# Attention and mixture of experts on eight cores: another order of loads, key sums and first attention steps, and biases loaded instead of spread by a matmul

## The chip, the cores and the metric

The kernel runs on all 8 cores of one Trainium2 chip, each with one image of the batch and without talking to the others. The metric is the device time of the slowest core in microseconds (us); a profiled execution also shows each core's span, from its first instruction to its last. In the rows PE is TensorE, PEld its weight loads, DVE VectorE, ACT ScalarE, POOL GpSimd and SP SyncE. A "q" behind an engine is its sequencer, which also issues DMAs. L12 is line 12 of the kernel.

## The reference, cut to what matters

```python
# conv attention, per image (C = 256 channels, L = 1024 tokens, 8 heads of 32)
xn = (x - mean_c(x)) / sqrt(var_c(x) + 1e-6)
Q, K = elu(heads(wq @ xn + bq)) + 1, elu(heads(wk @ xn + bk)) + 1
V = heads(wv @ xn + bv) / L
KV = einsum('bhld,bhlv->bhdv', K, V)
Z = 1 / (einsum('bhld,bhd->bhl', Q, K.sum(tokens)) + 1e-6)
x = x + wo @ (einsum('bhld,bhdv,bhl->bhlv', Q, KV, Z) * L) + bo
# mixture, per token (t = tokens of x, n = layernorm_c(t), E = 8 experts)
g = softmax(n @ W_gate + b_gate) - 0.25 * sigmoid(n @ W_thr + b_thr)
w = max(g, 0) / sum(max(g, 0))
t = t + sum_e w[e] * (n @ W_exp[e] + b_exp[e])
```

## The kernel before, in words

A core's 1024 tokens are 8 tiles of 128, taken in 4 pairs. Each engine runs a hand-written list of steps in a fixed order; semaphores are the only link between engines, so a step that waits holds all that stands behind it on its engine. The tiles live in SBUF from the start; nothing is streamed but the loads and the eight stores.

**Loads.** SyncE issues them in the order in which they stand: key weights, image pair 0 (`x_in`, channels by tokens, for the projections), tokens of pair 0 (`x_tok`, tokens by channels, for statistics and residual), image pairs 1, 2, 3, tokens 1, query weights, tokens 2, the wide biases `b_og`, tokens 3, then the later weights and four groups of expert weights `we_raw`. The key and query biases come as one row of 2 KB through ScalarE's queue.

**First stage, keys.** After a warm-up TensorE projects the keys of pair 0 with raw weights, forms the weight means (L959), spreads the bias row over 128 partitions by a 128 by 512 product (`spread_biases`, L952), and from pair 1 on uses the centred weights `k_w` that VectorE writes (L642). VectorE takes statistics of each pair's tokens (`input_stats`, L658 and L661), scales the keys in PSUM (`keys_out`, L684) and maps them after ScalarE's exponential (`keys_exp` L499, `keys_map` L689). GpSimd makes the reciprocal deviations; ScalarE writes the normalised tokens `n1` of pairs 0 to 2 (`normalise`, L492), GpSimd those of pair 3 (L328).

**Second stage, sums.** `add_keys(p)` (L993) accumulates normalised tokens by keys over all tiles in two banks, one for each half c of the channels, half 1 ahead of half 0 in each pair. Half 1 holds a column of ones, so that its last row is the key sum. ScalarE copies both banks to `xk` (`products_out`, L513), `sum_keys` (L999) picks the row out, `form_kv` (L1006) multiplies by the value weights, VectorE masks (`mask_kv`, L740), `form_mix` (L1015) multiplies by the output weights. The queries of pairs 2 and 3 are projected in single tiles between these (L931).

**First attention.** VectorE multiplies the queries of pair 0 by the key sum (`dot_queries(0)`, L708), sums, inverts, scales them (L722 to L733); TensorE turns them (`turn_queries`, L1030). ScalarE copies the mix (`mix_out`, L518), rounds an expert piece (`experts_high(6)`, L481) and copies the turned queries (`queries_out(0)`, L524), in this order. `attend(0)` needs both copies. The residual, turning of the tokens (L1057), the gate and the experts follow.

**Expert rounds.** For each tile TensorE runs the products with the experts' weights split in a rounded part and a rest (`we_hi`, `we_lo`; fp32r, one pass), turns the stacked gate weights `w_stack` (L1112, L1115, a transpose of 96 columns against a 128 by 128 identity) and multiplies them by the expert biases (L1124). ScalarE rounds the eight pieces of the weights (L481), VectorE takes the rest of pieces 0 and 2 (L652), GpSimd of the others (L347). The high part of piece 0 waits for the load of group 0, and so on.

Of the kernel before, what the change touches and what calls it, by code (L numbers as in the profile page):

```python
# [7 lines left out]
F32R = mybir.dt.float32r  # L8
# [27 lines left out]
B_COLS = 2 * C  # L36
B_ROW = P - 1
# [29 lines left out]
def build(nc, x_cm, x_tm, wk, wq, wv, wv_last, wo, b_rows, b_wide, w_gated, b_exp, out):  # L67
    ctx = ExitStack()
    with ctx:
# [13 lines left out]
        ones = sb("ones", [P, P])  # L83
# [4 lines left out]
        neg_half = sb("neg_half", [P, 8])  # L88
        cen_n = sb("cen_n", [P, P])
# [11 lines left out]
        b_o, b_g = b_og[:, 0:C], b_og[:, C:C + E + 1]  # L101
# [96 lines left out]
        ld_wv, ld_wo, ld_b, ld_be = (sem(n) for n in ("ld_wv", "ld_wo", "ld_b", "ld_be"))  # L198
        ld_og = sem("ld_og")
# [5 lines left out]
        const_set, ones_set, pad_set = sem("const_set"), sem("ones_set"), sem("pad_set")  # L205
        varied_set, n1_gp = sem("varied_set"), sem("n1_gp")
        w_pair_set, w_mean_done, w_set_in = sem("w_pair_set"), sem("w_mean_done"), sem("w_set_in")
        wo_mean, wo_set, bo_mean_set = sem("wo_mean"), sem("wo_set"), sem("bo_mean_set")
        bias_spread, bias_set = sem("bias_spread"), sem("bias_set")
# [37 lines left out]
        def _(sp):  # L247
# [6 lines left out]
            def load_experts(g):  # L254
                at = GROUPS[g]
# [16 lines left out]
            sp.dma_start(b_og[:, :], b_wide).then_inc(ld_og, 16)  # L272
# [7 lines left out]
            load_experts(2)  # L280
            load_experts(3)
# [8 lines left out]
        def _(gp):  # L290
            gp.iota(varied[:, :], [[30011, P]], base=0x3F800000, channel_multiplier=34567).then_inc(varied_set, 1)
            gp.memset(b_pad[0:B_ROW, :], 0.0).then_inc(pad_set, 1)
# [20 lines left out]
            gp.wait_ge(const_set, ROW_CONSTS)  # L313

# [22 lines left out]
            def add_bias(p):  # L337
                if p == 0:
                    gp.wait_ge(ld_og, 16)
# [86 lines left out]
            scale_input(0)  # L426
            scale_input(1)
# [7 lines left out]
            experts_low(3)  # L435
            experts_low(4)
            dot_queries(1)
# [817 lines left out]
```

## Time and profile before

| | us |
|---|---|
| time, median of 3 runs | 94.47 |
| time, all runs | 93.58, 94.47, 104.58 |
| profiled execution, its own time | 93.76 |
| its span on the slowest core (core 1) | 91.9 |
| spans of the eight cores | 89.9 to 91.9 |
| TensorE busy on core 1 | 86.8 (94%) |
| VectorE, GpSimd, ScalarE busy | 69.8, 62.0, 44.2 |

The profiled execution has 1.9 us outside the span. Busy shares are averages over stages with different limits, and a matmul's end is modelled, so the starts of successive matmuls tell more of TensorE than its busy time does.

### The profile page before, as it was taken

To read this page: it belongs to the slowest core of one execution; us is meant where nothing else is said; L and a number is where in the kernel's file an instruction comes from. 1 tells how busy PE (TensorE), PEld (TensorE's weight loads), DVE (VectorE), ACT (ScalarE), POOL (GpSimd) and SP (SyncE) were. 2 spreads that over 40 slices of the span, in tenths; PEclk is the share of its full clock that TensorE was granted. 3 is DMA by queue.
4 is the path that set the end of the run, shared out by engine and by line. 5 is a ranking of instruction groups with operands and counts; after the bars stand their busy time and mean duration, and the time that the engine had idled before them with its cause. 6 is when DMAs were issued, how large, how long until landed. Compare 5 with 4: busy or idle time off the path is not lost.

```text
span 91.9 us, 1713 instructions; the slowest of 8 cores (89.9 to 91.9 us)
## 1 busy us (share of the span) xinstructions
PE 86.8 (94%) x472; PEld 75.0 (82%) x472; DVE 69.8 (76%) x229; ACT 44.2 (48%) x131; POOL 62.0 (67%) x125
## 2 busy tenths in 40 slices
PE   6996999999999999999999999999999999999940
PEld 6983888888788888898888898898899899888840
DVE  1116788999859699899797997895885975989860
ACT  4100746779976767541545355246266156353100
POOL 6600638999999999530689998689838549458600
PEclk9999999999999999999999999999999999999997
DMA  1769999896000000000000101002001001001021
GB/s 31 218 149 307 292 305 312 252 325 254 10 7 0 0 0 0 0 4 0 7 0 0 57 0 56 4 0 64 0 0 57 0 0 57 0 0 57 7 61 57
DMA packets 4379, 6.78 MB, mean 74 GB/s; under 512 B 433, under 2 KB 1809, under 8 KB 4370
## 3 DMA queue, kind: packets, MB, share of 16 engines
q1 hardware_dynamic: 4368, 6.67, 23.4%
q8 instruction: 4, 0.07, 0.3%
q14 instruction: 5, 0.04, 0.2%
q10 hardware_dynamic: 2, 0.00, 0.0%
HBM read 5.62 MB, written 1.05 MB: 73 GB/s over the span
## 4 chain that ended last, share of the span: by engine, by line
PE 72%; DVE 8%; DMA 7%; ACT 5%; issue 2%; SPq 1%; DVEq 0%
PE bank L931 63%; DMA x_in<-in_x_cm 7%; ACT we_hi L481 3%; DVE bank L684 2%; DVE acc_last L865 2%; PE bank L1030 2%; PE bank L1057 2%; ACT q_e L503 1%; PE bank L1124 1%; PE bank L1006 1%; PE bank L1015 1%; ACT wo_c L461 1%; DVE bank L696 1%; PE bank L1112 1%; PE bank L999 1%
## 5 line engine op out<-in xcount | busy, mean ns | idle before, releaser
L931 PE MATMUL bank<-we_hi,n_hi 128*128 128x512 f32 (+2 forms) x82 | 22.8, 359 | 0.0
L931 PE MATMUL bank<-we_hi,n_lo 128*128 128x512 f32 (+2 forms) x82 | 21.8, 347 | 0.0
L931 PE MATMUL bank<-we_lo,n_hi 128*128 128x512 f32 (+2 forms) x82 | 21.6, 345 | 0.0
L931 PEld LDWEIGHTS bank<-we_lo,n_hi 128*128 128x128 f32 x82 | 14.2, 188 | 2.1
L931 PEld LDWEIGHTS bank<-we_hi,n_lo 128*128 128x128 f32 x82 | 14.1, 188 | 2.1
L813 DVE SCALAR_TENSOR_TENSOR acc<-bank,w_scale,acc 128x256 f32<-128x256 f32 x28 | 13.5, 481 | 0.8 <-PE bank L931 0.4
L931 PEld LDWEIGHTS bank<-we_hi,n_hi 128*128 128x128 f32 x82 | 13.2, 189 | 1.0
L534 ACT ACTIVATE square<-x 128x256 f32<-128x256 f32 x8 | 3.4, 419 | 12.0 <-DVE x L750 12.0
L347 POOL TENSOR_TENSOR we_lo<-we_raw,we_hi 128x512 fp32r<-128x512 f32 (+1 forms) x6 | 8.9, 1510 | 0.1
L397 POOL TENSOR_TENSOR triple<-bias_sum,x_in 128x256 f32<-128x256 f32 x7 | 5.2, 737 | 5.3 <-ACT x_in L572 5.2
L539 ACT ACTIVATE n_hi<-bank 128x256 fp32r<-128x256 f32 x8 | 3.1, 386 | 9.7 <-PE bank L1057 9.7
L931 PE MATMUL bank<-q_w,x_in 128*128 128x256 f32 x32 | 7.7, 379 | 0.0
L993 PE MATMUL bank<-k_o,n 128*128 128x256 f32 x32 | 7.2, 379 | 0.0
L993 PEld LDWEIGHTS bank<-k_o,n 128*128 128x128 f32 x32 | 6.1, 190 | 0.8
L931 PEld LDWEIGHTS bank<-q_w,x_in 128*128 128x128 f32 x32 | 5.9, 190 | 0.7
L931 PEld LDWEIGHTS bank<-k_w,x_in 128*128 128x128 f32 x24 | 4.5, 190 | 2.1 <-issue 1.5
L931 PE MATMUL bank<-k_w,x_in 128*128 128x256 f32 x24 | 5.4, 382 | 0.7 <-DMA x_in<-in_x_cm 0.7
L385 POOL TENSOR_TENSOR pair_sum<-x_in 128x256 f32<-128x256 f32 x7 | 5.1, 735 | 1.2 <-ACT x_in L555 1.2
L402 POOL TENSOR_TENSOR y<-acc,triple 128x256 f32<-128x256 f32 x7 | 5.2, 736 | 1.0
L317 POOL TENSOR_SCALAR var<-stats 128x2 f32<-128x2 f32 x4 | 0.8, 211 | 7.2 <-DVE stats L661 7.0
L391 POOL TENSOR_TENSOR bias_sum<-pair_sum,x_in 128x256 f32<-128x256 f32 x7 | 5.2, 738 | 0.0
L341 POOL TENSOR_TENSOR x_res<-x_tok,b_og 128x512 f32<-128x512 f32 x4 | 5.1, 1285 | 0.0
(138 smaller groups left out, 193.2 us busy)
## 6 DMA issues: line engine op xcount, KB each, us to landing
we_raw<-in_w_gated SPq DMA_DIRECT2D x3, 512.0 KB, 11.4
x_in<-in_x_cm SPq DMA_DIRECT2D x4, 256.0 KB, 6.9
x_tok<-in_x_tm SPq DMA_DIRECT2D x4, 256.0 KB, 8.3
out_x<-y SPq DMA_DIRECT2D x8, 128.0 KB, 2.0
we_raw<-in_w_gated SPq DMA_DIRECT2D x1, 522.0 KB, 9.9
wkq_t<-in_wk SPq DMA_DIRECT2D x1, 256.0 KB, 2.7
wkq_t<-in_wq SPq DMA_DIRECT2D x1, 256.0 KB, 8.3
wv_t<-in_wv SPq DMA_DIRECT2D x1, 256.0 KB, 8.5
```

Of the source, the lines that this page charges most:

```text
L341: gp.tensor_tensor(x_res[:, pair(p)], x_tok[:, pair(p)], b_o.unsqueeze(1).to_broadcast([P, 2, C]), ALU.add).then_inc(x_res_set, 1)
L347: gp.tensor_tensor(we_lo[:, k, cols], we_raw[:, k, cols], f32(we_hi[:, k, cols]), ALU.subtract).then_inc(we_lo_gp, 1)
L385: gp.tensor_tensor(pair_sum[:, :], scaled[:, t % 2, 0], scaled[:, t % 2, 1], ALU.add).then_inc(pair_set, 1)
L391: gp.tensor_tensor(bias_sum[:, :], pair_sum[:, :], scaled7[:, t % 2], ALU.add).then_inc(bias_sum_set, 1)
L397: gp.tensor_tensor(triple[:, :], bias_sum[:, :], b_term[:, t % 2], ALU.add).then_inc(triple_set, 1)
L402: gp.tensor_tensor(y[:, t], acc[:, t % 2], triple[:, :], ALU.add).then_inc(y_set, 1)
L481: act.activation(we_hi[:, k, padded(GROUPS[g])], we_raw[:, k, padded(GROUPS[g])], ACT.Copy).then_inc(we_hi_set, 1)
L534: act.activation(square[:, :], x2[:, i], ACT.Square, accum_out=power[:, i:i + 1]).then_inc(power_set, 1)
L539: act.activation(flat(n2_hi[:, t % 2]), p_tn[:, 0:C], ACT.Copy).then_inc(n2_hi_set, 1)
L813: dve.scalar_tensor_tensor(acc[:, i], psum, w_scale[:, i, e:e + 1], acc[:, i] if base is None else base, ALU.mult, ALU.add).then_inc(acc_s ...
L931: m = pe.matmul(to, a, b, start=first and n == 0, stop=last and n == len(terms) - 1)
L993: last = pe.matmul(xk_banks[c][:, 0:C], n1[:, t, half(c)], k_o[:, t], start=t == 0, stop=t == TILES - 1)
```

## The change

Image pair 1 is loaded ahead of the tokens of pair 0. The key bias comes as 128 rows of 1 KB behind image 2, the query bias as a further 256 columns of the wide biases; the bias product, its zeroed pad and ones are gone, and ScalarE adds the 1 in two activations. GpSimd writes `n1` of pair 0 as well. On ScalarE the exponentials of keys 0 and 1 come ahead of the normalising. Key sums: TensorE finishes half 1 of pairs 2 and 3 first, forms the key sum while half 0 is still unfinished, and `form_mix` comes behind the turning of queries 0. On VectorE the dot and scaling of queries 0 come ahead of the mask and of low piece 2; on GpSimd the dot of queries 1 comes ahead of low piece 4. The gate weights are turned by an fp32r matmul. The gate's ten columns of the expert weights are loaded by a DMA of their own, 40 bytes for each partition and half, and group 0 is ready when both have landed. The denominators of pairs 0 and 1 lie in SBUF instead of PSUM.

```diff
@@ tiles and banks @@
-        ones = sb("ones", [P, P])
+        ident_r = sb("ident_r", [P, P], F32R)
-        b_pad = sb("b_pad", [B_ROW + 1, B_COLS])
-        b_kq1 = sb("b_kq1", [P, 2 * C])
-        b_og = sb("b_og", [P, C + E + 1])
+        b_key_in = sb("b_key_in", [P, C])
+        b_wide_in = sb("b_wide_in", [P, 2 * C + E + 1])
+        b_k1, b_q1 = sb("b_k1", [P, C]), sb("b_q1", [P, C])
-        p_bkq = banks[6]
-        p_den = banks[6][:, 0:4 * HEADS]
@@ SyncE @@
             load_image(0)
+            load_image(1)
             load_tokens(0)
-            load_image(1)
             load_image(2)
+            sp.dma_start(b_key_in[:, :], b_key).then_inc(ld_b_key, 16)
             load_image(3)
             load_tokens(1)
             load_projection(1, wq)
             load_tokens(2)
-            sp.dma_start(b_og[:, :], b_wide).then_inc(ld_og, 16)
+            sp.dma_start(b_wide_in[:, :], b_wide).then_inc(ld_wide, 16)
...
-            load_experts(0)
-            load_experts(1)
+            load_experts(0, slice(0, GC))
+            load_experts(0, slice(GC, GROUPS[0].stop))
+            load_experts(1, GROUPS[1])
@@ GpSimd @@
-            gp.memset(b_pad[0:B_ROW, :], 0.0).then_inc(pad_set, 1)
...
+            gp.tensor_copy(ident_r[:, :], ident[:, :]).then_inc(ident_r_set, 1)
...
             scale_input(0)
+            normalise(0)
             scale_input(1)
...
             experts_low(1)
             experts_low(3)
+            dot_queries(1)
             experts_low(4)
-            dot_queries(1)
             experts_low(5)
@@ ScalarE @@
-            act.dma_start(b_pad[B_ROW:B_ROW + 1, :], b_rows).then_inc(ld_b, 16)
-            def projection_biases():
-                act.wait_ge(bias_spread, 1)
-                act.activation(b_kq1[:, :], p_bkq[:, :], ACT.Identity, bias=1.0).then_inc(bias_set, 1)
+            def key_bias():
+                act.wait_ge(ld_b_key, 16)
+                act.activation(b_k1[:, :], b_key_in[:, :], ACT.Identity, bias=1.0).then_inc(b_k_set, 1)
+            def query_bias():
+                act.wait_ge(ld_wide, 16)
+                act.activation(b_q1[:, :], b_q, ACT.Identity, bias=1.0).then_inc(b_q_set, 1)
...
             key_centres()
-            projection_biases()
-            normalise(0)
+            key_bias()
             keys_exp(0)
+            output_bias()
+            query_bias()
+            keys_exp(1)
             normalise(1)
-            output_bias()
-            keys_exp(1)
             normalise(2)
...
             queries_exp(1)
+            products_out(1)
             experts_high(4)
             output_weight_means()
-            products_out()
+            products_out(0)
+            key_sums_out()
             output_weights()
-            key_sums_out()
             experts_high(5)
             mix_out()
             experts_high(6)
@@ VectorE @@
             weight_pairs(1)
             keys_map(0)
-            input_stats(2)
             weights_in(1)
             keys_out(1)
+            input_stats(2)
+            keys_map(1)
             input_stats(3)
-            keys_map(1)
             input_means()
...
             queries_map(1)
-            experts_low(2)
             dot_queries(0)
-            mask_kv()
             denominator_sums(0)
             invert_denominators(0)
             scale_queries(0)
+            mask_kv()
+            experts_low(2)
             denominator_sums(1)
@@ TensorE @@
-            def spread_biases():
-                pe.wait_ge(ones_set, 2)
-                pe.wait_ge(pad_set, 1)
-                pe.wait_ge(ld_b, 16)
-                pe.matmul(p_bkq[:, :], ones[0:B_ROW + 1, :], b_pad[:, :], start=True, stop=True).then_inc(bias_spread, 1)
...
-            def add_keys(p):
+            def add_keys(p, columns=(1, 0)):
...
-                if p == PAIRS - 1:
-                    pe.wait_ge(n1_gp, 2)
+                if p in (0, PAIRS - 1):
+                    pe.wait_ge(n1_gp, 2 if p == 0 else 4)
                 else:
-                    pe.wait_ge(n1_set, 2 * p + 2)
+                    pe.wait_ge(n1_set, 2 * p)
...
-                for c in (1, 0):
+                for c in columns:
...
-                    pe.transpose(p_be[0:STACK, 0:P], f32(w_stack[:, t % 2]), ident[:, :]).then_inc(w_turned, 1)
+                    pe.matmul(p_be[0:STACK, 0:P], w_stack[:, t % 2], ident_r[:, :], start=True, stop=True).then_inc(w_turned, 1)
...
-            spread_biases()
...
             add_keys(1)
-            add_keys(2)
-            add_keys(3)
+            add_keys(2, (1,))
+            add_keys(3, (1,))
+            add_keys(2, (0,))
             sum_keys()
+            add_keys(3, (0,))
+            project_queries(2, 1)
             form_kv()
-            project_queries(2, 1)
-            form_mix()
             project_queries(2, 1, 1)
             turn_queries(0)
+            form_mix()
             project_queries(3, 1)
             attend(0)
```

Renamed semaphores, the host's arrangement of the inputs and the waits on `b_k_set`, `b_q_set` and `ident_r_set` ahead of the first use are left out of the diff.

## Rows read from the trace of the kernel before

**Rows 1.** The page: engines' busy time, granted clock, data rate.
```profile
PE 86.8 (94%) x472; PEld 75.0 (82%) x472; DVE 69.8 (76%) x229; ACT 44.2 (48%) x131; POOL 62.0 (67%) x125
...
PEclk9999999999999999999999999999999999999997
...
GB/s 31 218 149 307 292 305 312 252 325 254 10 7 0 0 0 0 0 4 0 7 0 0 57 0 56 4 0 64 0 0 57 0 0 57 0 0 57 7 61 57
```

**Rows 2.** The chain of waits, core 1: start us, us, what.
```profile
19.59 0.79 DVE bank L696 x2
...
20.41 0.69 ACT q_e L503
21.10 1.91 ACT we_hi L481 x4
...
23.09 0.68 ACT q_e L503
...
24.29 0.80 ACT wo_c L461 x4
```

**Rows 3.** Timeline, core 1: start, length, engine, line, tiles, idle before.
```profile
6.60 0.76 DVE L642 TENSOR_TENSOR k_w<-bank,wkq_t 128x256 f32<-128x256 f32 x2 [2.73 <-PE bank L959]
...
7.26 1.02 PE L952 MATMUL bank<-b_pad,ones 128*128 128x512 f32 x2
...
8.12 0.75 DVE L658 BATCH_NORM_STATS2 sums<-x_tok 128x6 f32<-128x256 f32 x2 [0.77 <-DMA x_tok<-in_x_tm]
...
8.98 5.42 PE L931 MATMUL bank<-k_w,x_in 128*128 128x256 f32 x24 [0.70 <-DMA x_in<-in_x_cm]
...
11.80 0.75 DVE L658 BATCH_NORM_STATS2 sums<-x_tok 128x6 f32<-128x256 f32 x2 [0.40 <-DMA x_tok<-in_x_tm]
...
14.87 0.76 DVE L642 TENSOR_TENSOR q_w<-bank,wkq_t 128x256 f32<-128x256 f32 x2 [0.32 <-PE bank L959]
```

**Rows 4.** Timeline, core 6: first product with the centred key weights.
```profile
7.91 5.34 PE L931 MATMUL bank<-k_w,x_in 128*128 128x256 f32 x24
```

**Rows 5.** Timeline, core 1, 25 to 30 us.
```profile
25.41 0.70 PE L999 MATMUL bank<-xk,last_row 128*128 128x256 f32 x2 [0.21 <-ACT xk L513]
...
27.70 1.03 PE L1015 MATMUL bank<-wo_c,kv 128*128 128x258 f32 x4
...
28.34 0.82 ACT L518 ACTIVATE mix<-bank 128x258 f32<-128x258 f32 x2 [0.50 <-PE bank L1015]
...
29.05 0.63 ACT L481 ACTIVATE we_hi<-we_raw 128x512 fp32r<-128x512 f32 x1
```

**Rows 6.** Timeline, core 1, 30 to 33 us.
```profile
30.15 0.60 ACT L524 ACTIVATE q_turn<-bank 128x512 f32<-128x512 f32 x1 [0.47 <-PE bank L1030]
...
30.82 1.12 PE L931 MATMUL bank<-mix,q_turn 128*128 128x258 f32 x4
...
32.64 0.38 PE L1057 MATMUL bank<-ident,x 128*128 128x128 f32 x2
```

**Rows 7.** DMA view: the main queue's packets; issues, KB each, landing us.
```profile
q1 hardware_dynamic: 4368, 6.67, 23.4%
...
we_raw<-in_w_gated SPq DMA_DIRECT2D x3, 512.0 KB, 11.4
...
b_og<-in_b_wide SPq DMA_DIRECT2D x1, 132.5 KB, 8.3
```

**Rows 8.** Timeline of TensorE, core 1, round one turning of the gate weights.
```profile
41.48 0.27 PE L1112 MATMUL bank<-ident,w_stack 128*96 128x128 f32 x1
...
42.05 0.63 PE L931 MATMUL bank<-we_lo,n_hi 128*128 128x512 f32 x2
42.51 0.63 PE L931 MATMUL bank<-we_hi,n_lo 128*128 128x512 f32 x2
```

**Rows 9.** Raw expert weights: the four issues (ns each, first, last) and landings.
```profile
L257 SPq DMA_DIRECT2D we_raw<-in_w_gated x4: 601/634/663, 8.8 to 11.7; - x4
...
DMA to landing us min/median/max: 9.9/11.0/12.0
```

More of the change, by code:

```diff
@@ L64, in padded, with build @@
     return slice(AHEAD + at.start, AHEAD + at.stop)
-def build(nc, x_cm, x_tm, wk, wq, wv, wv_last, wo, b_rows, b_wide, w_gated, b_exp, out):
+def build(nc, x_cm, x_tm, wk, wq, wv, wv_last, wo, b_key, b_wide, w_gated, b_exp, out):
     ctx = ExitStack()
@@ L197, in build @@
         ld_w = [sem("ld_wk"), sem("ld_wq")]
-        ld_wv, ld_wo, ld_b, ld_be = (sem(n) for n in ("ld_wv", "ld_wo", "ld_b", "ld_be"))
-        ld_og = sem("ld_og")
+        ld_wv, ld_wo, ld_b_key, ld_be = (sem(n) for n in ("ld_wv", "ld_wo", "ld_b_key", "ld_be"))
+        ld_wide = sem("ld_wide")
         ld_wv_last, wv_set = sem("ld_wv_last"), sem("wv_set")
@@ L338, in add_bias @@
                 if p == 0:
-                    gp.wait_ge(ld_og, 16)
+                    gp.wait_ge(ld_wide, 16)
                 gp.wait_ge(tm_loaded[p], 16)
@@ L479, in experts_high @@
                 k, g = PIECES[n]
-                act.wait_ge(ld_e[g], 16)
+                act.wait_ge(ld_e[g], 32 if g == 0 else 16)
                 act.activation(we_hi[:, k, padded(GROUPS[g])], we_raw[:, k, padded(GROUPS[g])], ACT.Copy).then_inc(we_hi_set, 1)
@@ L508, in key_sums_out, with products_out @@
                 act.activation(k_sum[:, :], p_ksum, ACT.Copy).then_inc(k_sum_set, 1)
-            def products_out():
-                for n, c in enumerate((1, 0)):
-                    act.wait_ge(keys_added, n + 1)
-                    act.activation(xk[:, c * C:(c + 1) * C], xk_banks[c][:, 0:C], ACT.Copy).then_inc(xk_set, 1)
+            def products_out(c):
+                act.wait_ge(keys_added, 2 - c)
+                act.activation(xk[:, c * C:(c + 1) * C], xk_banks[c][:, 0:C], ACT.Copy).then_inc(xk_set, 1)
             def mix_out():
@@ L692, in queries_in @@
             def queries_in(p):
+                if p == 0:
+                    dve.wait_ge(b_q_set, 1)
                 dve.wait_ge(q_projected, 2 * p + 2)
@@ L771, in gate_logits @@
                 if t == 0:
-                    dve.wait_ge(ld_og, 16)
+                    dve.wait_ge(ld_wide, 16)
                 dve.wait_ge(gated, t + 1)
@@ L1215 @@
     x_cm, x_tm = _np.ascontiguousarray(x_cm), _np.ascontiguousarray(x_tm)
-    rows = _np.concatenate([given("L0_conv_bk"), given("L0_conv_bq")])
-    wide = _np.concatenate([given(name) for name in ("L0_conv_bo", "L0_ffn_b_gate", "L0_ffn_b_thr")])
+    wide = _np.concatenate([given(name) for name in ("L0_conv_bq", "L0_conv_bo", "L0_ffn_b_gate", "L0_ffn_b_thr")])
     w_exp = given("L0_ffn_W_exp")
@@ L1222 @@
                                w_exp.transpose(1, 0, 2).reshape(C, E * C)], axis=1)
-    gated = _np.concatenate([fold(columns[:, g]).reshape(P, -1) for g in GROUPS], axis=1)
+    gated = _np.concatenate([fold(columns[:, g]).reshape(P, -1) for g in [slice(0, GC), slice(GC, GROUPS[0].stop), *GROUPS[1:]]], axis=1)
     b_exp = given("L0_ffn_b_exp")
@@ L1238 @@
         "wo": fold(given("L0_conv_wo").T),
-        "b_rows": _np.ascontiguousarray(rows.reshape(1, -1)),
+        "b_key": _np.ascontiguousarray(_np.broadcast_to(given("L0_conv_bk"), (P, C))),
         "b_wide": _np.ascontiguousarray(_np.broadcast_to(wide, (P, wide.shape[0]))),
```

32 lines of the change are left out of this document (13 added, 19 removed).

## The prediction, as it was recorded before the result

> **What bounds the kernel now.** I read the page first: TensorE is busy for 86.8 of 91.9 us, at the full clock until the end [rows 1]. So a gain must either take TensorE's own time away or close one of its few holes. The chain of waits tells where the holes are. From the expert stage on it is TensorE alone; before that it runs from the landing of image 1 over TensorE's keys to VectorE's queries, then through ScalarE's list (queries' exponential, four expert pieces, second exponential, a fifth piece, output weight means, copy of the products) to the key sum [rows 2]. The timeline gives the places. On core 1 TensorE has no work between the bias product and 8.98 us, where image 1 has landed; VectorE waits for the tokens of pair 0 until 8.12 and for those of pair 1 until 11.80, and later 0.32 us for TensorE's query weight means at 14.87 [rows 3]. On core 6 image 1 is there early and the first centred product starts at 7.91, right behind the bias product [rows 4]. The next hole is small: the key sum starts at 25.41, released by ScalarE's copy [rows 5]. From attend(0) at 30.82 on [rows 6] TensorE is dense, and what moves that moment moves the end one for one.
>
> **Start.** Loads land in the order of issue, and image 1 and the tokens of pair 0 have equal size, so they trade landings: image 1 at 8.12, tokens 0 at about 8.85 [rows 3]. The centred weights are ready at 7.36 (6.60 and 0.76), so core 1's product starts at about 8.25, 0.73 us earlier. The bias product itself is two instructions of 512 columns, 0.43 each at the 0.215 of 256 columns (24 in 5.42 us, less the tail of the last) [rows 3]: 0.86 us. On core 6 its removal gives about 0.66 up to the readiness of the weights; on core 1 it lies in the wait. TensorE alone gains 0.7 us on either kind of core.
>
> What is late next are the tokens. VectorE needs 3.28 us from the landing of tokens 0 to its readiness for those of pair 1 (8.12 to 11.80, less 0.40 idle) [rows 3]. Landing at 8.85 gives 12.13. The key bias, 128 KB ahead of image 3, is 0.44 us at the 300 GB/s that the page shows there [rows 1], so tokens 1 land at 12.24. That is 0.44 later than 11.80; the wait of 0.32 at 14.87 goes, since TensorE is early. All that VectorE does up to the queries is the same work in another order, so the queries' step at 19.59 [rows 2] comes 0.1 later. The new query bias must be there for keys 1: the wide biases landed 8.3 us behind their issue [rows 7], and get two times 0.44 later, with ScalarE's 0.4 behind; that is just in time, 0 to 0.3, taken as 0. The key bias is one activation of 256 columns behind the centres, no later than the 512 columns of before: 0. GpSimd's normalising of pair 0 (two operations of 0.6) lies in idle time: 0. Net of the start at the queries: +0.1 (between -0.4, if the tokens do not move, and +0.4).
>
> **Key sum.** ScalarE's list sets it. The fifth piece (0.52, from 23.77 to 24.29) and the weight means (0.80) no longer stand ahead of the first copy [rows 2]. Its second exponential starts at 23.09 and takes 0.68, so the copy starts at 23.8 and the key sum at 24.2 to 24.3, with the 0.1 of the start, instead of 25.41: 1.15 earlier. TensorE was through its key products about 25.1 and is now 0.5 to 0.7 earlier with 0.86 moved behind: it comes there at 23.7 and idles 0.5; its gain of the start is lost in this wait. But work has been put behind the key sum: before, form_mix came 2.29 behind it (25.41 to 27.70 [rows 5]). Now there stand the sum 0.43, half 0 of pair 3 0.86, a query tile 0.86, form_kv 0.90 (eight of 128 columns), a second query tile 0.86 and the turning 0.44: 4.35 us. form_mix starts at 28.6, 0.9 later.
>
> **First attention.** Before, attend(0) came 3.12 behind form_mix. The turned queries could be copied only at 30.15, since the turning stood behind the mix [rows 6]. Now it stands ahead, but ScalarE's order is unchanged: first copy 0.64 behind form_mix's start, both done 1.46 behind it (29.16), expert piece 6 to 1.98 (29.68) [rows 5], then the copy of the turned queries, 0.6 at 30.15, and 0.07 to TensorE [rows 6]: attend(0) starts 2.57 behind form_mix. TensorE has 0.87 and 0.86 of work in that time and idles 0.8. That gives 28.6 + 2.57 = 31.15 against 30.82, +0.3. VectorE's dot, sums and scaling, with the mask between, ended at most 4.0 behind the key sum (25.41 to 30.15, less 0.7 for the turning and its signal [rows 5, 6]); the turning now stands 3.9 behind it and the mask is out of the way, so this costs 0, and if it did not end in time up to 0.2. The mask itself ends while TensorE turns. Low piece 2 and GpSimd's pieces 4 to 7 have until the experts behind 34 us: 0. Of the +0.3 some 0.05 may be returned up to the turning of tokens at 32.64 [rows 6]: +0.25.
>
> **Gate weights.** One turning costs 0.10: from its start at 41.48 to the second product group at 42.05 are 0.57, and a group of two 512-column products takes 0.46 (42.05 to 42.51) [rows 8]. In one-pass fp32r 512 columns take 0.23, so 128 would take 0.06, if the weight load stays hidden: 0.04 less, eight times, 0.3. No row shows an fp32r product that narrow; the other bound is the rate of two-pass fp32, 0.215, which adds 0.1 each, +0.9. I take -0.3, since the products of 512 and 256 columns scale with their columns. By the Trainium skill, TensorE: Matmul & The Clock Gate, section Back-to-back issue gap, 128 columns take 56 ns alone but some 81 in a stream with weight loads; by the second figure the estimate would be -0.15. No run here shows either.
>
> **Loads.** 256 KB more are 0.9 us at 300 GB/s [rows 1]. The four expert loads landed 9.9 to 12.0 us behind their issue [rows 9]; the first two are used from 21.1 on by the four pieces of 1.91 us together [rows 2], and the second one, issued 0.65 behind the first at 8.8 [rows 9], lands at the median of its kind, 11.4 [rows 7], at 20.9, against a use at 22.1. So it has over a microsecond, and 0.9 fits. The gate's own DMA adds 256 packets. 4368 packets took 23.4% of 16 engines' span, 79 ns each [rows 7]; 16 more on each engine are 0 to 1.3 us. I take 0.3: cost 0.
>
> **Sum.** 93.76 + 0.25 - 0.3, and the 0.1 of the start is in the 0.25: 93.7 for an execution like the profiled one. That one is 0.7 below the median of the runs and 0.2 above their lowest; I forecast 93.9, nearer the profiled one. About 2% is what a measurement of this kernel can tell from no change.
>
> **Rivals.** (1) The early start is kept, chance 0.25. It needs VectorE's queries earlier than I say and a ScalarE that has the turned queries ready: 0.4 at the start, and the 0.8 hole ahead of attend(0) mostly closed, for instance because form_mix runs earlier. For it speaks that several holes go; against it ScalarE's written order. 93.9 - 1.2 = 92.7. (2) Expert loads come late, chance 0.1: place, ScalarE's expert pieces 2 and 4, with the copies to the key sum and to form_kv behind them. It decides once the second group lands behind 22.1: 20.9 + 0.9 + 1.3 = 23.1, up to 1.0 late and, as TensorE has nothing else to do there, +1.0: 94.9, slower than before. For it: small packets added ahead of it; against: the margin of over 1 us. The Trainium skill, DMA: Bandwidth & Descriptors, section Specifications, asks for at least 512 bytes a transfer for line rate, below which the engine reads, modifies and writes; the 40-byte pieces are far under that, and by this rule the load costs more than its bytes. No row of before has such a load. (3) Narrow fp32r runs at the two-pass rate or slower, chance 0.1: 93.9 + 0.3 + 0.9 = 95.1. (4) Image 1 does not land earlier, because whatever is third is slow, chance 0.05: the start stays at 8.98, and since ScalarE's list covers it, 93.9 again. The forecast itself has 0.5.
>
> **Range and chances.** Rival 1 and the lower ends of the start reach 92.5; rivals 2 and 3 reach 95.1, and with the spread of medians 95.3. Faster by over 2% (below 92.6): part of rival 1, 0.12. Slower by over 2% (over 96.4): rivals 2 and 3 together, 0.04. Within 2%: 0.84.
>
> **What would show it.** Right: core 1's first centred product at 8.2 to 8.4; the tokens of pair 0 at about 8.85; VectorE's first query step within 0.3 of 19.6; the key sum at 24.2, released by ScalarE, with TensorE idle ahead of it; form_mix near 28.6; TensorE idle 0.6 to 0.9 ahead of attend(0), released by ScalarE's copy of the turned queries; 0.53 instead of 0.57 about a gate turning. Wrong: if attend(0) comes before 30.3, if an expert piece waits for a DMA, or if a gate turning takes over 0.12.

## The result, and the profile after

| | before | after |
|---|---|---|
| time, median (lowest to highest), 6 runs each | 94.03 (92.84 to 104.58) | 104.21 (103.67 to 104.86) |
| profiled execution, its own time | 93.76 | 103.67 |
| its spans | 89.9 to 91.9 | 93.8 to 101.8 |

The ratio is 1.120, with a 95% interval of 1.115 to 1.125: slower, where no difference was forecast, and outside the range of 92.5 to 95.3. Ratios, here and below, are of fast executions: within 1.5% of the fastest of their kernel, and without one die running longer than the other at a lower clock. All six executions of the changed kernel had cores at a clock of 0.83 to 0.84, and two of the six of before took over 103 us, so the 1.120 sets cores at a low clock against undisturbed ones. Two things add up. The first is a later schedule on every core. The second is the clock of TensorE, for which the cores have to be looked at one by one (span and mean granted clock of three cores of the changed kernel):

```profile
core 0: 94.2 us, clock 0.996
core 1: 93.8 us, clock 0.997
core 2: 101.8 us, clock 0.832
```

Cores 2 to 5 ran at about 0.83, the others at about 1.0, and the slowest core is the metric. The page is that of core 2, which was as busy as before [rows 1] on a lower clock:

```profile
PE 97.1 (95%) x470; PEld 84.4 (83%) x470; DVE 72.9 (72%) x228; ACT 43.4 (43%) x130; POOL 63.3 (62%) x127
...
PEclk9999988888888888888888888888888888888886
```

By stretches of 1 us, core 2 (length, busy share and instructions of PE, PEld, DVE, ACT, POOL; then granted clock, DMA share, GB/s):

```profile
10.00:11.00 1.00, 1.00 (x6) 0.88 (x5) 0.90 (x3) 0.01 (x1) 0.79 (x3) 1.00 0.91 257
11.00:12.00 1.00, 1.00 (x7) 0.86 (x6) 1.00 (x5) 0.69 (x1) 0.83 (x2) 0.98 0.97 311
12.00:13.00 1.00, 1.00 (x5) 0.60 (x4) 0.75 (x3) 0.00 (x0) 0.75 (x2) 0.81 1.06 316
```

The clock falls at 12 us from 1.00 to 0.81 and stays. On core 0 it did not fall, so core 0 shows the schedule alone. It ends at 94.2 where core 0 of before ended at 91.7. Its timeline in the first stage:

```profile
8.08 5.52 PE L930 MATMUL bank<-k_w,x_in 128*128 128x256 f32 x24
...
9.13 0.75 DVE L659 BATCH_NORM_STATS2 sums<-x_tok 128x6 f32<-128x256 f32 x2 [1.11 <-DMA x_tok<-in_x_tm]
...
18.37 1.37 DVE L667 TENSOR_SCALAR mean<-stats,bo_mean 128x8 f32<-128x8 f32 x1
18.43 1.27 POOL L338 TENSOR_TENSOR x_res<-x_tok,b_wide_in 128x512 f32<-128x512 f32 x1
...
20.07 0.70 POOL L316 TENSOR_TENSOR rstd<-var,neg_half 128x2 f32<-128x2 f32 x1
...
20.88 0.88 DVE L685 SCALAR_TENSOR_TENSOR bank<-bank,rstd,b_k 128x256 f32<-128x256 f32 x2 [0.36 <-POOL rstd L316]
...
21.67 0.88 DVE L699 SCALAR_TENSOR_TENSOR bank<-bank,rstd,b_q 128x256 f32<-128x256 f32 x2
...
23.28 0.89 PE L986 MATMUL bank<-k_o,n 128*128 128x256 f32 x3 [1.81 <-DVE k_o L690]
```

Core 0 of before, the same steps:

```profile
15.87 1.27 POOL L341 TENSOR_TENSOR x_res<-x_tok,b_og 128x512 f32<-128x512 f32 x1
...
17.67 0.70 POOL L319 TENSOR_TENSOR rstd<-var,neg_half 128x2 f32<-128x2 f32 x1
17.79 0.22 DVE L666 TENSOR_SCALAR mean<-stats,bo_mean 128x8 f32<-128x8 f32 x1
...
19.50 0.87 DVE L696 SCALAR_TENSOR_TENSOR bank<-bank,rstd,b_kq 128x256 f32<-128x256 f32 x2
```

The early start is there (8.08; 9.08 on core 0 of before). But VectorE's first query step is at 21.67, not at 19.50 (on core 1, for which the forecast was worked out, at 21.16), and TensorE, which ran pairs 1 to 3 of these products in one piece on core 0 of before, idles 1.81 us for the mapped keys. Two rows say why. GpSimd's list has its bias sum `x_res`, 1.27 us, ahead of the deviations of pair 3 in both kernels. Before, it ran at 15.87, well ahead of their statistics; now the statistics of pairs 2 and 3 come late, and it runs just when the deviations are wanted. And VectorE's step of eight means, 0.22 us before, takes 1.37: it ends with GpSimd's operation. The second stage of the same core of the changed kernel:

```profile
26.27 0.70 PE L992 MATMUL bank<-xk,last_row 128*128 128x256 f32 x2 [0.16 <-ACT xk L513]
...
28.60 1.27 POOL L351 TENSOR_TENSOR q_dot<-q_o,k_sum 128x512 f32<-128x512 f32 x1 [0.43 <-ACT k_sum L509]
...
29.02 1.41 DVE L733 TENSOR_TENSOR qz<-q_o,z 128x512 f32<-128x512 f32 x1
...
30.48 0.66 PE L1023 MATMUL bank<-ident,qz 128*128 128x128 f32 x4
...
30.97 1.04 PE L1008 MATMUL bank<-wo_c,kv 128*128 128x258 f32 x4
...
32.85 0.59 ACT L524 ACTIVATE q_turn<-bank 128x512 f32<-128x512 f32 x1
...
33.49 0.70 PE L930 MATMUL bank<-mix,q_turn 128*128 128x258 f32 x2 [0.62 <-ACT q_turn L524]
```

The key sum is at 26.27 (before 25.41 [rows 5], forecast 24.2), form_mix 4.70 behind it (forecast 4.35), attend(0) 2.52 behind that (forecast 2.57), released by ScalarE's copy with 0.62 of idle ahead of it, as forecast. In all attend(0) is 2.8 later than on core 0 of before (30.73; 30.82 on core 1 [rows 6]), and core 0 ends 2.5 later. TensorE's idle time ahead of the key sum is 0.16, where 0.5 was forecast.

### The profile page after: what moved, and what is told of

The parts are those of the page before. It is cut to its first block, busy times and chain, and to the rows that moved or that the text cites. A ratio compares the mean times of both kernels' runs of the same rounds, so it can differ in the third digit from the quotient of the medians.

```text
span 101.8 us, 1710 instructions; the slowest of 8 cores (93.8 to 101.8 us)
## 1 busy us (share of the span) xinstructions
PE 97.1 (95%) x470; PEld 84.4 (83%) x470; DVE 72.9 (72%) x228; ACT 43.4 (43%) x130; POOL 63.3 (62%) x127
## 4 chain that ended last, share of the span: by engine, by line
PE 86%; DVE 4%; POOL 3%; issue 2%; ACT 1%; DVEq 0%; POOLq 0%
PE bank L930 68%; PE bank L986 4%; PE bank L945 3%; PE bank L1050 2%; PE bank L1023 2%; POOL rstd L316 1%; DVE bank L685 1%; POOL x_res L338 1%; PE bank L942 1%; PE bank L952 1%; PE bank L1118 1%; PE bank L1008 1%; PE bank L999 1%; DVE bank L699 1%; DVE sums L659 1%
## 5 line engine op out<-in xcount | busy, mean ns | idle before, releaser
L930 PE MATMUL bank<-we_hi,n_hi 128*128 128x512 f32 (+2 forms) x82 | 24.9, 389 | 0.0
L930 PE MATMUL bank<-we_hi,n_lo 128*128 128x512 f32 (+2 forms) x82 | 23.9, 377 | 0.0
L930 PE MATMUL bank<-we_lo,n_hi 128*128 128x512 f32 (+2 forms) x82 | 23.9, 377 | 0.0
L930 PEld LDWEIGHTS bank<-we_lo,n_hi 128*128 128x128 f32 x82 | 16.4, 219 | 2.0
L930 PEld LDWEIGHTS bank<-we_hi,n_lo 128*128 128x128 f32 x82 | 16.4, 219 | 2.0
L930 PEld LDWEIGHTS bank<-we_hi,n_hi 128*128 128x128 f32 x82 | 15.3, 220 | 0.8
L986 PE MATMUL bank<-k_o,n 128*128 128x256 f32 x32 | 9.3, 442 | 0.4 <-DVE k_o L690 0.4
L930 PE MATMUL bank<-q_w,x_in 128*128 128x256 f32 x32 | 9.3, 436 | 0.0
L930 PEld LDWEIGHTS bank<-q_w,x_in 128*128 128x128 f32 x32 | 7.0, 222 | 1.2
L750 DVE SCALAR_TENSOR_TENSOR x<-bank,mean,x_res 128x256 f32<-128x256 f32 x8 | 3.8, 471 | 2.6 <-PE bank L930 2.6
```

What stands on the lines that cost most here:

```text
L750: dve.scalar_tensor_tensor(x2[:, t % 4], p_o[:, 0:C], mean1[:, t:t + 1], x_res[:, t], ALU.subtract, ALU.add).then_inc(x2_set, 1)
L930: m = pe.matmul(to, a, b, start=first and n == 0, stop=last and n == len(terms) - 1)
L986: last = pe.matmul(xk_banks[c][:, 0:C], n1[:, t, half(c)], k_o[:, t], start=t == 0, stop=t == TILES - 1)
```

## The experiments

Kernels that begin with a_ are the changed one with something undone; those with b_ are the kernel before with a part of the change. "Fallen" counts the executions in which at least one pair of cores (0 and 1, 2 and 3, 4 and 5 or 6 and 7; they always fell together) had a mean granted clock below 0.93. The median is over all executions of the row, the fallen ones too. The span is the median over all cores with a clock above 0.99, which is the schedule alone. The ratios are to before on the same chip; a dash stands where too few executions were left for one.

| kernel | chip | median us (n) | ratio (95%) | fallen | span |
|---|---|---|---|---|---|
| before | 3 | 93.0 (43) | | 5 of 43 | 90.7 |
| a_stats_back | 3 | 93.90 (6) | 1.0105 (1.008 to 1.013) | 1 of 6 | 91.6 |
| a_order_back | 3 | 97.13 (5) | 1.0455 (1.043 to 1.048) | 0 of 5 | 93.8 |
| b_image_first | 3 | 93.67 (7) | 1.0055 (1.002 to 1.009) | 1 of 7 | 91.0 |
| b_turn | 3 | 92.85 (12) | 0.9998 (0.998 to 1.002) | 0 of 12 | 90.6 |
| after_same | 3 | 97.08 (6) | 1.043 (1.040 to 1.046) | 1 of 6 | 93.6 |
| b_no_spread | 3 | 93.70 (13) | 1.004 (1.000 to 1.008) | 5 of 13 | 90.8 |
| b_start | 3 | 93.41 (12) | 1.0053 (1.003 to 1.008) | 1 of 12 | 91.0 |
| a_gp_order | 3 | 96.92 (6) | 1.0244 (1.021 to 1.028) | 0 of 6 | 93.1 |
| before | 13 | 96.42 (17) | | 6 of 17 | 91.0 |
| b_stats | 13 | 104.02 (8) | - | 6 of 8 | 93.6 |
| b_second | 13 | 95.65 (8) | 1.0187 (1.011 to 1.026) | 3 of 8 | 92.95 |
| b_second_swap | 13 | 95.76 (6) | 1.0134 (1.004 to 1.023) | 2 of 6 | 92.3 |
| a_swap | 13 | 94.14 (12) | 1.0067 (1.002 to 1.011) | 1 of 12 | 91.6 |
| before | 4 | 93.1 (30) | | 3 of 30 | 90.7 |
| after_again | 4 | 104.06 (6) | - | 5 of 6 | 93.6 |
| b_second_again | 4 | 95.28 (6) | 1.0223 (1.018 to 1.026) | 1 of 6 | 92.8 |
| b_second_psum | 4 | 93.65 (9) | 1.0059 (1.004 to 1.008) | 0 of 9 | 91.3 |
| b_second_both | 4 | 93.93 (13) | 1.0007 (0.996 to 1.005) | 2 of 13 | 90.8 |
| a_order_again | 4 | 97.55 (6) | - | 1 of 6 | 93.8 |
| b_start_again | 4 | 102.65 (6) | - | 5 of 6 | 91.15 |

### Which part costs the schedule

**a_stats_back**, VectorE's old order of statistics in the changed kernel:

```diff
             keys_map(0)
+            input_stats(2)
             weights_in(1)
             keys_out(1)
-            input_stats(2)
-            keys_map(1)
             input_stats(3)
+            keys_map(1)
```


> The changed kernel with VectorE's statistics where they were before (pair 2 behind the map of keys 0, pair 3 ahead of the map of keys 1). Two losses are to be told apart. Schedule theory: GpSimd's bias sum (1.27 us) got ahead of the deviations of pair 3 because these statistics came late, and it also held VectorE's small means for 1.36 us; then, on cores at full clock, the first query step goes from 21.7 back to 19.6 to 20.0 and the span from 94 to about 92. Rival (the tokens of pair 0, landing later, set that moment): the query step stays above 21. Clock theory (the granted clock of 0.81 comes from TensorE's denser start): pairs of cores still fall to 0.81 in most executions, time about 102. Rival (the clock falls because of the holes at 21 to 23 us): it no longer falls, 94 or less.

Measured 93.90 on the chip where after_same, the changed kernel again, takes 97.08: this move alone is 3.2 us. The timeline of its core 0:

```profile
15.31 1.28 POOL L338 TENSOR_TENSOR x_res<-x_tok,b_wide_in 128x512 f32<-128x512 f32 x1
...
16.60 0.23 DVE L667 TENSOR_SCALAR mean<-stats,bo_mean 128x8 f32<-128x8 f32 x1
...
18.56 0.88 DVE L699 SCALAR_TENSOR_TENSOR bank<-bank,rstd,b_q 128x256 f32<-128x256 f32 x2
...
23.15 0.70 PE L992 MATMUL bank<-xk,last_row 128*128 128x256 f32 x2
```

GpSimd's bias sum ends before the means begin; they take 0.23, the query step is at 18.56 and the key sum at 23.15, which is earlier than forecast.

**a_order_back**, the load order of before in the changed kernel (`load_tokens(0)` ahead of `load_image(1)`):

> The changed kernel with the tokens of pair 0 loaded ahead of image 1 again, all else changed. If the early image is what lets TensorE run dense from 7.3 us and the clock fall at 12 us, about as many executions as with the kernel before (two of six) show a fallen pair of cores, and the median is near 95. If the missing bias product does it, nearly all still fall and the time stays near 104. At full clock the span stays near 94, since the VectorE order is unchanged.

97.13, as after_same: the load order is not the loss.

**after_same**, no edit:

> The changed kernel again, with nothing undone, beside the other kernels of this call. If the lowered clock belongs to the change, pairs of cores fall to 0.81 in nearly all executions here too and the time is 103 to 105. If it belonged to the chip or the hour of the first measurement, it falls no oftener than in the kernel before (2 of 18 in the call ahead), and the time is 95.5 to 97.5: the 2.5 us of the schedule, and up to 1.3 more where the clock drops for some us behind TensorE's hole.

97.08, ratio 1.043: on this chip the schedule shows without the fallen clock. The span is 2.9 us longer, the time 4.1. Part of the rest is a second effect of TensorE's hole. On 16 of the 48 cores of the six executions the mean clock was 0.98, and these ended at 94.9 instead of 93.6. Core 2 of its profile, in the columns of the stretches above:

```profile
21.00:22.00 1.00, 0.00 (x0) 0.00 (x0) 1.00 (x3) 0.90 (x2) 1.00 (x3) 1.00 0.77 270
...
23.00:24.00 1.00, 1.00 (x4) 0.73 (x3) 1.00 (x3) 1.00 (x3) 1.00 (x2) 0.50 0.18 70
...
26.00:27.00 1.00, 1.00 (x6) 0.83 (x5) 0.00 (x0) 1.00 (x4) 1.00 (x2) 0.98 0.00 0
```

TensorE has no work at 21 to 22 us, then runs at 0.50, its 1.2 GHz level, in the stretches from 23 to 26, and is at the full clock by 27. Among the 43 executions of before on this chip one core showed such a mean.

**b_stats**, the statistics' new order in the kernel before (the diff of a_stats_back reversed):

> The kernel before with nothing but VectorE's statistics moved as the change moves them. Schedule theory: this part alone costs about what undoing it returned (3.2 us), so 95 to 96.5: GpSimd takes its bias sum ahead of the deviations of pair 3 and holds VectorE's small means for over 1 us, and on some cores the clock drops to 0.5 for some 3 us behind the hole. Rival (it costs only together with the later tokens of the new start): under 1 us.

The span is 93.6 against 91.0: this one move makes the whole loss of the schedule by itself (means 1.35 us, first query step 21.78). The median of 104.02 says nothing of its own, since 6 of 8 executions of it and 6 of 17 of before had fallen pairs.

**a_gp_order**, GpSimd's list in the changed kernel:

```diff
             scale_input(2)
-            add_bias(0)
             scale_input(3)
+            add_bias(0)
```


> The changed kernel with one swap on GpSimd: the deviations of pair 3 ahead of the bias sum of pair 0. Schedule theory: GpSimd's list is what holds keys 3, so the swap alone, with VectorE's statistics left late, takes back 0.8 to 1.5 of the 2.1 us at the first query step. If the late statistics themselves hold it, it takes back under 0.4. The rest of the loss, at the key sum and ahead of attend(0), stays in both.

```profile
18.04 0.23 DVE L667 TENSOR_SCALAR mean<-stats,bo_mean 128x8 f32<-128x8 f32 x1
...
19.75 1.27 POOL L338 TENSOR_TENSOR x_res<-x_tok,b_wide_in 128x512 f32<-128x512 f32 x1
20.09 0.88 DVE L699 SCALAR_TENSOR_TENSOR bank<-bank,rstd,b_q 128x256 f32<-128x256 f32 x2
```

With the bias sum moved, the same late statistics give means of 0.23 and a query step at 20.09 instead of 21.67, and TensorE's hole is 0.56 instead of 1.81. Part of that difference of 1.6 is that the means themselves start at another moment in the two executions. Counted from the start of the means, the query step comes 1.71 later on core 0 of before, 3.30 in the changed kernel and 2.05 here, and within 0.1 of that on the other cores: GpSimd's bias sum is 1.25 us, through both ways, and the rest is the late statistics themselves. The span regains only 0.5: the second stage takes the rest, as GpSimd's low pieces now hold the addition to the denominators (0.79 instead of 0.17). The ratio of 1.024 rests on three of the six executions. In the other three, none of them with a fallen pair, one core ended at 96.4 to 97.5 and the time was 98.3 to 99.3; the median of all six, 96.92, is no better than that of after_same, and what held those cores is open.

### The start and the turning

**b_image_first**, image 1 ahead of tokens 0 in the kernel before; **b_no_spread**, before without the bias product and with loaded biases; **b_start**, both; **b_turn**, before with the fp32r turning alone (diffs: those parts of the change's own).

> The kernel before with only the image of pair 1 loaded ahead of the tokens of pair 0; the bias product stays. Clock theory by the load order: clock falls in most executions, 103. Clock theory by the bias product: falls in a third of the executions as before. At full clock both give 93.5 to 94.5, since VectorE's wait for the tokens takes what TensorE gains.

> The kernel before without the bias product: the key bias as 128 rows behind image 2, the query bias in the wide biases, two activations in place of one. TensorE loses 0.86 us of work, which on most cores lay in a wait. If the fall of the clock comes from the bias product's absence, many executions fall. Else: no fall beyond the kernel before's share, and 92.5 to 93.3, the bias product having been hidden in the wait for image 1.

> The kernel before with both parts of the new start: image 1 ahead of the tokens of pair 0 and no bias product. TensorE then runs dense from about 7.3 us. If the dense start brings the clock down, this kernel falls in most executions and reads 102 to 104. If the start costs nothing but is no use, 92.8 to 93.8 at full clock: VectorE's statistics come 0.4 later, its wait for TensorE goes.

> The kernel before with only the turning of the gate weights as an fp32r product. By the prediction 0.3 us faster; by the trace of the changed kernel nothing, as a round takes 7.16 us in both (rival: the weight load is no longer hidden). For the clock: as often fallen as with the kernel before, if the cause lies ahead of 12 us.

The first three are 0.4 to 0.55% slower, 0.4 to 0.5 us: neither half of the start gains, and both together cost no more than one. For b_no_spread the interval only just leaves out no difference. TensorE's early start is lost in the wait for ScalarE's copy ahead of the key sum (0.54 to 0.60 us idle there on cores 0, 1 and 6 of b_start, 0.21 before [rows 5]). The turning is 0.9998: nothing. The changed kernel's rows on TensorE, core 0, give the same:

```profile
44.17 0.22 PE L1106 MATMUL bank<-ident_r,w_stack 128*96 128x128 f32 x1
...
44.75 0.62 PE L930 MATMUL bank<-we_lo,n_hi 128*128 128x512 f32 x2
45.21 0.63 PE L930 MATMUL bank<-we_hi,n_lo 128*128 128x512 f32 x2
```

From the turning to the second group are 0.58, less 0.46 for the first one: 0.12, against 0.11 from the rows of before [rows 8]. 128 columns cost no less in fp32r than as an fp32 transpose, and 0.12 is more than either of the two figures for 128 columns that the prediction gives.

### The second stage

**b_second** is the kernel before with the changes to key sum, dots, pieces and denominators; **b_second_swap** and **a_swap** (which also has a_stats_back's edit) carry this on ScalarE:

```diff
             mix_out()
-            experts_high(6)
             queries_out(0)
+            experts_high(6)
```


> The kernel before with only the second stage changed (key sum within the accumulation, dot ahead of low piece, mix behind the turning). By the prediction's sum 0.2 to 0.3 slower: attend(0) waits for ScalarE's copy of the turned queries, 2.57 us behind form_mix. Rival from the trace of the changed kernel: VectorE's scaling of the queries is held by GpSimd's dot (1.41 us instead of 0.82), which adds up to 0.6, so 0.5 to 0.9 slower.

> As the second stage alone, and ScalarE copies the turned queries ahead of expert piece 6. By the prediction TensorE's hole ahead of attend(0) closes by 0.5, so this is 0.5 faster than the second stage alone and 0 to 0.4 faster than the kernel before. If TensorE's hole there was set by something else, no difference between the two.

> The changed kernel with the statistics put back and the same swap on ScalarE. From 93.9 by 0.5 to 93.4, so still 0.3 to 0.5 behind the kernel before, because the new start costs 0.5; it ties only if start and second stage share a loss.

b_second is 1.9% slower (1.1 to 2.6), more than either sum expected of it, and its attend(0) is at about 32.3 on the cores at full clock, where before had 30.5. The key sum is early, at 23.6 to 24.3 as forecast for it, but form_mix comes 5.8 behind it, not 4.35. The swap brings attend(0) 2.0 behind form_mix instead of 2.5, as worked out; in the time that is some 0.5%, which the intervals of the two ratios do not tell from nothing. a_swap is the changed kernel without the late statistics and without the piece ahead of the queries' copy: 1.0067, some 0.6 us slower than before, a little more than expected. Here a wait shows that the late queries of the changed kernel had hidden, on three of eight cores; core 0:

```profile
22.78 1.15 ACT L482 ACTIVATE we_hi<-we_raw 128x512 fp32r<-128x512 f32 x2 [0.88 <-DMA we_raw<-in_w_gated]
```

The load of the second expert group lands at 22.8 to 23.2 and holds ScalarE's list 0.9 to 1.1 us. That is rival 2 with its place and its landing (23.1).

**b_second_again** repeats b_second, **b_second_psum** puts the denominators of pair 0 back into PSUM, **b_second_both** has that and the swap:

```diff
             def summed(p):
+                if p == 0:
+                    return banks[5][:, C:C + 2 * HEADS]
                 return den[:, pair(p)].rearrange("p t h -> p (t h)")
```


> The kernel before with only the second stage's changes (key sum within the accumulation, dot ahead of low piece, denominators in SBUF), once more, as the partner of the next two. Expected as before it: 1.5 to 2.3% slower than before, scaling of queries 0 about 1.4 us instead of 0.8, addition to the denominators about 1.2 instead of 0.2, attend(0) 1.8 us later.

> The same with one thing altered: the denominators of pair 0 lie in PSUM, in columns of the bank that the copied products have left free. Theory A (VectorE's small SBUF-only operations are held until GpSimd's running operation ends): the addition to the denominators falls from about 1.2 back to about 0.2 us, the scaling of the queries starts up to 1 us earlier but is still held, TensorE's idle time ahead of the turning shrinks, and 0.3 to 1 us of the time comes back (0.3 to 1%). Theory B (the addition is long for another reason, such as ScalarE's or a DMA's writes): it stays long and nothing comes back. Theory C (the hold only moves to the next operation, the scaling, which ends when GpSimd's operation ends, as before): the addition is short, the scaling longer by as much, and the time unchanged.

> The same once more, with ScalarE's copy of the turned queries ahead of expert piece 6. With the turning early and the copy ahead, attend(0) can start with the copies of the mix: at about 31.0 to 31.3 instead of 32.6. Theory A: the two holes were all that made the second stage slower, and the time is within 0.5% of before. Rival: the expert piece and what stands behind it are then late for the experts, and nothing comes back beyond b_second_psum.

Core 0 of b_second_again:

```profile
23.94 0.61 PE L995 MATMUL bank<-xk,last_row 128*128 128x256 f32 x2
...
26.18 1.27 POOL L353 TENSOR_TENSOR q_dot<-q_o,k_sum 128x512 f32<-128x512 f32 x1 [0.65 <-ACT k_sum L507]
...
26.35 1.14 DVE L722 TENSOR_SCALAR den_e<-den 128x16 f32<-128x16 f32 x1
...
27.81 1.42 DVE L729 TENSOR_TENSOR qz<-q_o,z 128x512 f32<-128x512 f32 x1
...
29.28 0.66 PE L1026 MATMUL bank<-ident,qz 128*128 128x128 f32 x4 [1.25 <-DVE qz L729]
...
29.77 1.04 PE L1011 MATMUL bank<-wo_c,kv 128*128 128x258 f32 x4
```

Core 1 of b_second_psum:

```profile
25.65 1.27 POOL L353 TENSOR_TENSOR q_dot<-q_o,k_sum 128x512 f32<-128x512 f32 x1 [0.66 <-ACT k_sum L507]
25.81 0.17 DVE L725 TENSOR_SCALAR den_e<-bank 128x16 f32<-128x16 f32 x1
...
26.31 1.16 DVE L732 TENSOR_TENSOR qz<-q_o,z 128x512 f32<-128x512 f32 x1
...
27.52 0.66 PE L1029 MATMUL bank<-ident,qz 128*128 128x128 f32 x4
```

In both, the addition to the denominators starts 0.16 to 0.17 us behind GpSimd's dot. Reading SBUF it takes 1.14 and ends when the dot does (26.18 + 1.27 = 27.45); reading PSUM it takes 0.17. It takes 0.17 on all 8 cores of b_second_psum, on seven of which it starts 0.15 to 0.21 behind the dot. In b_second_again it is long on six cores; on the other two (2 and 4) it starts 0.08 to 0.09 ahead of the dot and takes 0.17. That leaves theory B (another cause) and theory C (the hold moves on to the scaling, which in fact fell to 1.16) without ground. The Trainium skill, SBUF — State Buffer, section SBUF: two separate sides, says that the port pair VectorE and GpSimd share is an exclusive lock: whichever of the two starts first, on VectorE's side an operation in a two-port mode or with two inputs in SBUF, keeps it for its whole instruction. For the addition the trace agrees, with these numbers. Two rows above do not fit it as it stands. The means of the changed kernel start at 18.37, 0.06 ahead of GpSimd's bias sum, and are held to its end all the same; it is 0.05 to 0.07 ahead, and 1.35 to 1.37 long, on every core of the changed kernel's trace. And on core 0 of before they start 0.12 behind GpSimd's step of 0.70 us for the deviations (`rstd`, two elements a partition) and take 0.22. So the recorded starts decide the case only to about a tenth of a microsecond, and not every GpSimd operation holds VectorE; which ones do was not tried. The turning is 4.1 instead of 5.3 behind the key sum, and 1.5 us of the time come back (median spans 92.8 to 91.3, ratios 1.022 to 1.006). With the swap as well, attend(0) is at 30.1, and the ratio is 1.0007. These two holes, the held addition and the late copy, were what the second stage cost. Without them it gains nothing either: on core 0 of b_second_both the key sum is at 23.5, 1.9 earlier than on that of before, and form_mix 4.6 behind it instead of 2.3.

### The fallen clock

**after_again** is the changed kernel once more, on chip 4; then **a_order_again** (a_order_back) and **b_start_again** (b_start) on the same chip:

> The changed kernel, nothing altered, once more on whichever chip is given. Theory A (the fall of the granted clock to 0.81 is a trait of the chip and its moment, not of the change): pairs of cores at a low clock are about as frequent as in the runs of the kernel before beside it, and the time without them is 97.1, as the second measurement gave, 4 to 4.5% over before. Theory B (the change brings the fall about): at least half of the executions have such pairs, with the kernel before beside it clearly fewer, and the median is near 104.

> The changed kernel with the tokens of pair 0 loaded ahead of image 1 again. The changed kernel had pairs of cores at a granted clock of 0.81 from about 12 us on in 11 of 12 executions of two measurements (one of them beside 3 of 20 of the kernel before on the same chip) and in 1 of 6 of a third. Theory A (the fall comes from TensorE's start, dense from about 7 us on all cores at once, as image 1 is there early): no more falls than in the kernel before beside it, and 97 us. Theory B (it comes from what follows): falls in most executions, 104 us. If neither this nor the next one falls more than before, the chip is one that doesn't show it, and the question stays open.

> The kernel before with the changed start alone (image 1 first, biases loaded, no bias product). Theory A (the start brings the falls about): falls in most executions, median near 102 to 103 us. Theory B (it is what follows the start): as many falls as in the kernel before beside it, and a median 0.3 to 0.8% over before.

after_again had 5 of 6 executions with fallen pairs and 104.06, before beside it 3 of 20; its one undisturbed execution took 95.96. On which chip the first result was taken is not on record. So it was no accident, nor is it the chip alone: after_same, on chip 3, had fallen pairs in 1 of 6. b_start_again, which has nothing but the changed start, fell in 5 of 6, a_order_again, the changed kernel without the early image, in 1 of 6. Taken together on chip 4: with image 1 ahead 10 of 12, without it 7 of 64 (before 3 of 30, a_order_again 1 of 6, the three b_second kernels 3 of 28). Core 1 of b_start_again, whose clock fell between 12 and 13 us:

```profile
6.26 1.03 PE L934 MATMUL bank<-wkq_t,x_in 128*128 128x256 f32 x4
7.27 5.75 PE L934 MATMUL bank<-k_w,x_in 128*128 128x256 f32 x24
```

Core 1 of a_order_again, which kept it:

```profile
6.35 1.03 PE L930 MATMUL bank<-wkq_t,x_in 128*128 128x256 f32 x4
8.00 5.20 PE L930 MATMUL bank<-k_w,x_in 128*128 128x256 f32 x23 [0.62 <-DMA x_in<-in_x_cm]
```

The early image takes away the wait of 0.62 that stands between the raw and the centred products when tokens 0 are loaded first. What is shown is that on this chip the falls come with image 1 ahead. after_again and a_order_again differ in nothing else (5 of 6 against 1 of 6, in two sets of runs); both kernels with the early image also lack the bias product, and whether the image alone would do was not tried there. That it does so by closing this gap on many cores at once is argued, not shown: no kernel kept the early image and put a gap in. On chips 3 and 13 the early image did nothing of the kind (chip 3: 4 of 37 executions with it, 10 of 73 without; chip 13: 1 of 12 in a_swap, 17 of 39 without). b_no_spread, which lacks only the bias product, fell in 5 of 13 beside 3 of 25 of before in the same set of runs: too few to say that its absence does nothing. The Trainium skill, TensorE: Matmul & The Clock Gate, section Seeing it yourself, tells of a current limiter that takes a whole die to 13/16 of the clock once three of its cores run dense matmuls. The level agrees, 0.81. The extent does not: in the profiled execution cores 2 and 3 fell while 0 and 1 of their die kept 1.0, and in three of b_start_again's five fallen executions a pair fell without the other pair of its die. Nor does the condition: before keeps TensorE busy for 94% of the span on core 1 [rows 1], and 76 of its 90 executions on the three chips had no fallen pair.

## Why the prediction was wrong

- **Early start, load order, key bias:** the direction held, the size only in part. On core 1 the product was forecast at 8.25, within 8.2 to 8.4, and came at 7.00 (on core 0 at 8.08, 1.0 earlier than before); the tokens came at 8.64 on core 1 and 9.13 on core 0 (forecast 8.85). The net at the queries was forecast at +0.1 with a bound of +0.4; the time of b_start is 0.5 us longer. The lower clock of TensorE was in no term and no rival, though one of the three times of before on record was 104.58.
- **"All that VectorE does up to the queries is the same work in another order": the step that failed first.** The order was the price. Moving `input_stats(2)` and `(3)` behind other steps let a 1.27 us sum on GpSimd fall on the moment when the deviations were wanted and hold VectorE's means. The query step was forecast 0.1 later and is 2.1 later on core 0 (1.6 on core 1), and undoing the move returns 3.2 us of the time. This alone takes the kernel out of the range: after_same, mostly without fallen clocks, is at 97.1, and the range ended at 95.3.
- **Key sum:** forecast at 24.2 to 24.3. It was there or earlier wherever the statistics were not late (23.6 to 24.3 on the cores of b_second at full clock, 23.1 to 24.1 in a_stats_back). In the changed kernel it inherits the error: 26.27 on core 0, 25.75 on core 1. That ScalarE releases it held there; the idle time ahead of it was 0.16, not 0.5.
- **From the key sum to form_mix:** 4.35 forecast, 4.70 measured. The scaling of the queries, taken at its old length (0.82 on core 1 of before, 0.69 on core 0), was 1.41 behind GpSimd's dot. With an early key sum the addition to the denominators is held too, and it is 5.8. The move of the denominators from PSUM to SBUF was listed in the change and costed nowhere.
- **From form_mix to attend(0):** 2.57 forecast, 2.52 measured, with the idle time and its releaser as said.
- **Turning of the gate weights:** -0.3 forecast, 0 measured. The scaling with columns, read from 256 and 512, does not reach 128.
- **Loads:** in the changed kernel no expert piece waited for a DMA, but only since the queries are late; with the statistics put back, rival 2 appears on three cores of a_swap and one of a_stats_back. It is not what made the change slower. What the 40-byte pieces have in it was not tried by itself. Rivals 1, 3 and 4 did not happen.

On core 0 the terms close: 31.15 forecast for attend(0), +2.07 by the late key sum, +0.35 by the held scaling, -0.05 behind it, 33.5 measured. On core 1 they do too: 31.15, +1.5, +0.35, -0.05, and 32.97 measured. On top come the clock of 0.50 behind the hole on some cores, 1.3 us there, and the fallen clock, some 7.5 us: in the profiled execution the cores that kept theirs ended at 93.8 to 94.2, those that fell at 101.5 to 101.8.

No version beat before: the best, b_second_both, equals it.

## What to carry to other kernels

Before a step is called "the same work in another order", list for each other engine what becomes ready first after the move: an engine with a fixed list will run its long, unurgent step just there. Count VectorE's small steps between SBUF tensors at the length of whatever GpSimd may be running, and keep their input in PSUM where a bank is free. When a kernel runs on all cores, look at each core's granted clock first, and repeat a surprising time on another chip before looking for it in the schedule.

## What the runs showed of the hardware

- A 128 by 16 addition on VectorE takes 0.17 us from PSUM. From SBUF it took 1.12 to 1.18 where GpSimd's 128 by 512 product had started 0.14 to 0.18 us earlier, and 0.17 where that started 0.08 to 0.09 later (b_second and b_second_again).
- The 128 by 8 means went from 0.22 to 1.37, to the end of GpSimd's 128 by 512 sum, although that is recorded as starting 0.05 to 0.07 us after them; beside GpSimd's 128 by 2 step of 0.70 us, started 0.12 earlier, they kept 0.22.
- Behind a hole of 1.8 to 2.0 us TensorE was granted 0.50 for some 3 us on some cores and not on others: in after_same core 2 (hole of 1.93) fell, core 0 (1.79) and core 1 (2.01) kept 1.00.
- The granted clock falls to 0.81 in pairs of cores, in the traces shown at 12 to 13 us and for the rest of the execution. How often differs from chip to chip, and on chip 4 it went with image 1 being loaded early.
